# Attention with both head pairs' scores and masks in one piece, and earlier routing in the first feed-forward layer

## The diff under test

The mask's and the bf16 identity's tiles get a second part, so that the mask is added by matmuls over 64 partitions, two for each head; heads 0 and 1 lie on the two halves of the array. Both pairs' scores stand between `turn_prob` 1 and 2. The routing inside attention goes from 4 to 3 steps per slot, and its counting, ranking and scatter start three slots later. In the first feed-forward layer the sparse chunks' routing goes from 3 to 4 steps per slot, and starts earlier; the scatter starts at slot 50 for 58.

```diff
-A_ROUTE, A_COUNT, A_PLAN, A_RANK, A_DISPATCH = 14, 44, 45, 48, 49
-A_HEAD, A_MIX = 47, 55
+A_ROUTE, A_COUNT, A_PLAN, A_RANK, A_DISPATCH = 14, 47, 48, 51, 52
+A_HEAD, A_MIX, A_ROUTING = 47, 57, 3
...
-                for h in range(2):
-                    diagonal = scores[pair][h][:, :].rearrange("p (a n) -> p a n", a=2)[:, :, 0:P]
-                    mm = nc.tensor.matmul(diagonal, w["ident_b"][:, :], w["mask"][:, :], start=False, stop=True)
+                for part in range(2):
+                    for h in range(2):
+                        side_rows = slice(h * HD, (h + 1) * HD)
+                        diagonal = scores[pair][h][:, :].rearrange("p (a n) -> p a n", a=2)[:, :, 0:P]
+                        mm = nc.tensor.matmul(diagonal, w["ident_b"][side_rows, part, :], w["mask"][side_rows, part, :],
+                                              start=False, stop=(part == 1))
                 mm.then_inc(scores_done, 1)
...
                 if soft:
                     turn_prob(c, k - 1, 0, live)
+                if soft:
+                    turn_prob(c, k - 1, 1, live)
                 if live:
                     score(c, k, 0)
+                    score(c, k, 1)
                 if soft:
-                    turn_prob(c, k - 1, 1, live)
                     turn_prob(c, k - 1, 2, live)
                 if k % QUADS == 1 and k // QUADS + 1 < NB:
                     turn_xn(c, k)
                 if k % QUADS == 1 and k >= LEAD_A:
                     turn_y(c, k)
-                if live:
-                    score(c, k, 1)
                 in_k_bank(c, k)
                 if soft:
                     weigh_values(c, k - 1, live, last)
...
-                    m = 4 * (k - 2 * QUADS * q_.sparse - A_ROUTE)
-                    for i in range(max(m, 0), min(m + 4, SPARSE_STEPS)):
+                    m = A_ROUTING * (k - 2 * QUADS * q_.sparse - A_ROUTE)
+                    for i in range(max(m, 0), min(m + A_ROUTING, SPARSE_STEPS)):
                         route(q_, i)
...
-FIRST_AT = {1: 3, 2: 12, 3: 20, 4: 28, 5: 36, 6: 47, 7: 76}
-COUNT_AT, PLAN_AT, PLACE_AT, PLACE_GAP, WEIGH_AT = 50, 51, 56, 5, 62
-SCATTER_AT = [58 + (5 * i) // 2 for i in range(2 * SPARSE * CT)]
-CLEAR_AT = tuple(range(16, 52, 3))
+FIRST_AT = {1: 3, 2: 10, 3: 16, 4: 22, 5: 28, 6: 45, 7: 76}
+COUNT_AT, PLAN_AT, PLACE_AT, PLACE_GAP, WEIGH_AT = 41, 42, 48, 5, 56
+SCATTER_AT = [50 + (5 * i) // 2 for i in range(2 * SPARSE * CT)]
+CLEAR_AT = tuple(range(13, 49, 3))
...
-                        for i in route_steps(at, q_, g, 3):
+                        for i in route_steps(at, q_, g, 4 if q_.n <= DENSE + 1 else 3):
                             route(q_, i)
```

More of the change, by code:

```diff
@@ L205, in count @@
             pe.wait_ge(route_step, steps_before(order, last + 1))
-            pe.wait_ge(w["padded"], 1)
+            pe.wait_ge(w["padded"], 4)
             take_misc(count_read, 1)
@@ L396, in plan @@
             elif i == 2:
-                dve.wait_ge(w["padded"], 1)
+                dve.wait_ge(w["padded"], 4)
                 ins = V.tensor_copy(scan[:, 0, PAD:], b.cnt_p[:, :])
@@ L1538, in routing @@
                 for q_ in later:
-                    m = 4 * (k - 2 * QUADS * q_.sparse - A_ROUTE)
-                    for i in range(max(m, 0), min(m + 4, SPARSE_STEPS)):
+                    m = A_ROUTING * (k - 2 * QUADS * q_.sparse - A_ROUTE)
+                    for i in range(max(m, 0), min(m + A_ROUTING, SPARSE_STEPS)):
                         route(q_, i)
-                m = 4 * (k - A_HEAD)
-                for i in range(max(m, 0), min(m + 4, DENSE_STEPS) if m >= 0 else 0):
+                m = A_ROUTING * (k - A_HEAD)
+                for i in range(max(m, 0), min(m + A_ROUTING, DENSE_STEPS) if m >= 0 else 0):
                     route(head, i)
@@ L1727, in ffn_first @@
         with ExitStack() as room:
-            two = two_parts(room, nc, "f1_", 0, {10: 1, 54: 2, 83: 3}, 3)
+            two = two_parts(room, nc, "f1_", 0, {10: 1, 53: 2, 83: 3}, 3)
             d = dense_buffers(room, nc, "f1_", b)
@@ L1947, in _ @@
             nc.gpsimd.iota(w["tile_i"][:, :], [[P, CT]], base=0, channel_multiplier=CHUNK).then_inc(const_step, 1)
-            nc.gpsimd.memset(w["mask"][:, :], 0.0).then_inc(const_step, 1)
-            nc.gpsimd.memset(w["ident_b"][:, :], 0.0).then_inc(const_step, 1)
+            nc.gpsimd.memset(w["mask"][:, :, :], 0.0).then_inc(const_step, 1)
+            nc.gpsimd.memset(w["ident_b"][:, :, :], 0.0).then_inc(const_step, 1)
             pool.wait_ge(const_step, 9)
             nc.gpsimd.affine_select(out=w["before"][:, :], in_=w["before"][:, :], compare_op=ALU.is_gt, fill=0.0,
-                                    base=0, pattern=[[1, P]], channel_multiplier=-1)
@@ L1953, in _ @@
[L1953 to L1959, removed]
+                                    base=0, pattern=[[1, P]], channel_multiplier=-1).then_inc(const_step, 1)
@@ new lines, in _ @@
+            nc.gpsimd.tensor_copy(w["tile_no"][:, :], w["tile_i"][:, :]).then_inc(const_step, 1)
+            pool.wait_ge(const_step, 11)
+            done = 11
+            for side in range(2):
+                for part in range(2):
+                    mask = w["mask"][side * HD:(side + 1) * HD, part, :].rearrange("p (a b) -> p a b", a=2)
+                    nc.gpsimd.affine_select(out=mask, in_=mask, compare_op=ALU.is_ge, fill=MASKED, base=part * HD,
+                                            pattern=[[0, 2], [-1, P]], channel_multiplier=1).then_inc(const_step, 1)
+                    pool.wait_ge(const_step, done + 1)
+                    ident = w["ident_b"][side * HD:(side + 1) * HD, part, :]
+                    nc.gpsimd.affine_select(out=ident, in_=ident, compare_op=ALU.not_equal, fill=1.0, base=part * HD,
+                                            pattern=[[-1, P]], channel_multiplier=1)\
+                        .then_inc(w["padded"], 1)
+                    done += 1
+                    pool.wait_ge(w["padded"], 2 * side + part + 1)
@@ L2251, in macaron @@
         w["gw"], w["bias"], w["ident"] = sb("gw", [P, E]), sb("gate_bias", [P, E]), sb("ident", [P, P])
-        w["ident_b"], w["mask"] = sb("ident_b", [P, P], BF16), sb("mask", [P, 2 * P], BF16)
+        w["ident_b"], w["mask"] = sb("ident_b", [P, 2, P], BF16), sb("mask", [P, 2, 2 * P], BF16)
         w["ones"], w["before"] = sb("ones", [P, P], BF16), sb("before", [P, P], BF16)
```

## The computation

```python
x = x + 0.5 * ffn(layernorm(x))      # 64 experts + 1 shared, top 8 of 64 within 4 of 8 groups
x = x + attn(layernorm(x))
x = x + 0.5 * ffn(layernorm(x))

def attn(x):                          # H = 16 heads, K = V = 64, M = 256 tokens per row
    Q, Kt, Vt = (einsum('bmd,hdk->bhmk', x, P) for P in (P_q, P_k, P_v))
    logits = einsum('bhmk,bhnk->bhmn', Q, Kt) / sqrt(64)
    logits = where(causal, logits, -inf)
    o = einsum('bhmn,bhnv->bhmv', softmax(logits), Vt)
    return einsum('bhmv,hdv->bmd', o, P_o)

def ffn(x):                           # sum over experts of w_dense[e] * (silu(x@wg) * (x@wu)) @ wd, + the shared expert
    ...
```

## Baseline

| what | value |
|---|---|
| time, median of 3 runs | 1602.76 us (1602.5 to 1604.09) |
| the profiled execution: its time, its span | 1606.79 us, 1605.1 us |
| busy share of the span | PE 93%, PEld 65%, DVE 75%, ACT 49%, POOL 45% |
| attention, first to last mask matmul | 534.8 to 1116.3 us |
| busy in 700 to 800 us (attention) | PE 97.57, DVE 89.17, ACT 74.54 us |
| busy in 380 to 400 us (dense part to quads) | PE 7.62, POOL 17.28 us |
| granted clock of PE in 360 to 380, 380 to 400, 400 to 420, 420 to 440 us | 1.00, 0.78, 0.79, 1.00 |
| last scatter (L492) of the second feed-forward layer | starts at 1188.5 us |

### Profiler output for the unedited kernel

The page is one execution under the profiler, slowest core; times in us unless marked ns, Lnnn a source line. Parts: engine busy times, 40 slices in busy tenths (PEclk is TensorE's granted clock), DMA queues, the critical chain, the costliest instruction groups (busy, mean ns, idle before and its releaser), DMA issues. The chain is left out here.

```text
span 1605.1 us, 28294 instructions
## 1 busy us (share of the span) xinstructions
PE 1489.7 (93%) x9013; PEld 1039.0 (65%) x9013; DVE 1203.4 (75%) x3461; ACT 788.4 (49%) x2179; POOL 720.0 (45%) x1093
## 2 busy tenths in 40 slices
PE   5899989996999899999999998988999999998998
PEld 2346656664888677777777776666446886445665
DVE  4699988774574588989898988655587854887776
ACT  2344323222455577777777776666323553332222
POOL 1000088887232243333333205655760223878860
PEclk9999999998999899999999999999999999999999
DMA  9987655652887100000000001111554785665773
GB/s 186 208 244 214 165 127 147 151 150 65 217 224 205 45 25 25 23 25 22 23 24 23 16 1 34 47 37 37 147 126 126 214 229 145 140 152 135 159 160 75
DMA packets 202048, 181.36 MB, mean 113 GB/s; under 512 B 39409, under 2 KB 154289, under 8 KB 201905
## 3 DMA queue, kind: packets, MB, share of 16 engines
q1 hardware_dynamic: 175056, 132.34, 34.8%
q0 software_dynamic: 16384, 33.59, 7.4%
q10 hardware_dynamic: 10464, 13.63, 2.5%
HBM read 121.83 MB, written 57.67 MB: 112 GB/s over the span
## 5 line engine op out<-in xcount | busy, mean ns | idle before, releaser
L904 ACT ACTIVATE f_hid<-banks 128x512 f32<-128x512 f32 (+1 forms) x264 | 157.6, 597 | 452.6 <-PE banks L864 221.0
L492 POOL DMA_INDIRECT x_rows<-r_xk,r_idx x256 | 260.3, 1017 | 142.5 <-issue 52.6
L876 PE MATMUL banks<-f_hid,wd 128*128 128x512 f32 x528 | 276.4, 608 | 16.5 <-DVE f_hid L955 16.3
L942 DVE TENSOR_TENSOR f_hid<-banks,f_hid 128x512 f32<-128x512 f32 (+1 forms) x264 | 181.5, 688 | 98.4 <-ACT f_hid L904 88.3
L528 POOL DMA_INDIRECT a_g<-y_rows,r_idx x128 | 127.8, 998 | 238.9 <-ACT a_probT L1463 95.3
L859 PE MATMUL banks<-r_xT_d,gu 128*128 128x512 f32 (+1 forms) x396 | 195.0, 620 | 4.7 <-DMA wd<-in_L_ffn_We_down 3.1
L955 DVE TENSOR_TENSOR f_hid<-f_mix_wide,f_hid 128x512 f32<-128x512 f32 x256 | 176.2, 688 | 28.0 <-DMA f_mix_wide<-mix_rows 24.5
L862 PE MATMUL banks<-f_x_high,gu_low 128*128 128x512 f32 x330 | 190.5, 577 | 0.0
L1463 ACT COPY a_probT<-banks 128x512 f32<-128x512 f32 x192 | 106.4, 588 | 104.0 <-PE banks L1326 103.2
L876 PEld LDWEIGHTS banks<-f_hid,wd 128*128 128x128 f32 x528 | 100.2, 193 | 88.1 <-issue 46.7
L528 POOL DMA_INDIRECT f_g<-y_rows,r_idx x128 | 129.0, 1008 | 35.8 <-issue 20.7
(11 more groups left out here) (252 smaller groups left out, 3248.7 us busy)
## 6 DMA issues: line engine op xcount, KB each, us to landing
f_mix_wide<-mix_rows SPq DMA_DIRECT2D x124, 512.0 KB
x_rows<-zero ACTq DMA_DIRECT2D x12, 1024.0 KB, 5.6
f1q_xq<-x_rows SPq DMA_DIRECT2D x48, 256.0 KB, 3.3
y_rows<-f1q_yq SPq DMA_DIRECT2D x48, 256.0 KB, 2.7
f2q_xq<-x_rows SPq DMA_DIRECT2D x48, 256.0 KB, 3.2
y_rows<-f2q_yq SPq DMA_DIRECT2D x48, 256.0 KB, 2.4
x_rows<-r_xk,r_idx POOLq DMA_INDIRECT x256
wd<-in_L_ffn_We_down SPq DMA_DIRECT2D x7, 512.0 KB, 10.7
```

The costliest lines, as they stand in the source:

```text
L492: nc.gpsimd.indirect_dma_start(x_rows[:, :], bass.IndirectOffsetOnAxis(ap=b.idx[:, f, CT * k + t, j:j + 1], axis=0), b.xk[:, k, t, :], Non ...
L876: mm = nc.tensor.matmul(acc[:, :], w["wd"][0:rows, 2 * p, :], d.hid[0:rows, g % HIDS, :], start=(p == 0), stop=(p == PAIRS))
L904: nc.scalar.activation(d.hid[0:rows, g % HIDS, :], gate_bank[g % 3][0:rows, :], ACT.Silu)\
L942: nc.vector.tensor_tensor(d.hid[0:rows, g % HIDS, :], up_bank[g % 3][0:rows, :], d.hid[0:rows, g % HIDS, :], ALU.mult).then_inc(gated, 1)
```

## Forecast, written ahead of the run

The prediction took PE to hold the chain in attention and summed 1603 + 16 (attention) - 11 (first feed-forward layer) + 4 (second layer) = 1612 us, range 1594 to 1628 us, with a chance of 0.62 for slower.

## Measured

The edit cost 1.2% of the run time.

The changed kernel takes 1624.29 us (median of 9 runs, 1617.79 to 1630.25), the kernel before 1603.58 us (10 runs, 1600.98 to 1605.44): a ratio of 1.0124, 95% interval 1.0106 to 1.0142. It is slower by about 21 us. The spans of the two profiled executions, 1605.1 and 1625.3 us, differ by 20.2 us.

The account below looks back on a forecast made before the run.

Parts of the forecast that it names:

- Attention, forecast +16 us: In attention, joined scores delay the weighing of the values; about 0.25 us left in each of 64 slots, +16 us.
- The shift itself: In each attention slot, the last third of the transposes and the weighing of the values start 0.8 us later.
- the turns that fill the gap: In attention, small transposes of the row's input and output fill PE's idle time, giving back about 0.24 us a slot.
- the time in which PE had already waited for DVE: In attention, PE's earlier waits for DVE, 15.4 us in 44 slots, give back most of 0.35 us a slot.
- the routing's smaller portions: In attention, routing in smaller portions helps the give-back from PE's waits for DVE; no size of its own.
- In the last slots: Late attention slots, within the forecast of about 0.25 us lost in each of 64 slots.
- First feed-forward layer, forecast -11 us: First layer: scatter eight slots earlier removes PE's token wait and its clock sag, less routing's cost; net -11 us.
- PE's wait for tokens that POOL scatters: In the first feed-forward layer, the 14.6 us wait goes because the scatter starts eight slots earlier.
- The denser routing: First layer: routing moves into a stretch where DVE and PE are busy 39.0 and 39.2 of 40 us; 6 us lost.
- The clock: In the first feed-forward layer, PE's clock sags after the token wait; removing the wait saves some 3 us.
- Second feed-forward layer, forecast +4 us: Second layer's scatter starts later, 18 more lists fall behind attention, and it may end after the dense chunk: +4 us.
- The strongest way to the other side: Joined scores save more, DVE's waits swallow the rest; attention level, only first layer's 14.6 us counts: 1590 us; faster 0.26.

## Looking back

### Why the prediction was wrong

The direction was forecast, slower, and the measured 1624 us lies within the stated range; but the forecast of 1612 us had 9 us of a loss of 20.7 us. It was a sum of three terms.

**Attention, forecast +16 us, measured +26 us (24.2 us in slots 1 to 46, 1.8 us behind them).** A slot is the time from one weighing of the values to the next. The mechanism was read rightly. With both pairs' scores ahead of the last third of the transposes, nothing covers ScalarE's two copies, and PE idles up to 1.16 us before the weighing of the values; over the whole attention the page shows 60.5 us of it, for 2.7 us before. This is the main cause of the measured outcome. It is shown both ways: the new order alone, put on the old kernel, cost 41.3 us in 46 slots and made the kernel 2.74% slower; the changed kernel with the old order was 1.26% faster than the kernel before; and with the new order kept but the values copied ahead of the last third on ScalarE, 20.9 us came back of the 26.0 us in 46 slots by which the new order is longer than the old, all else equal. The Trainium skill says in "TensorE: Matmul & The Clock Gate", section "Architectural detail: the array is 16× 32×32, not 1× 128×128", that ScalarE and VectorE take their instructions strictly in order; the trace agrees, as the values' copy, whose input had long been there, ran only behind the copy of the last third (632.75 behind 632.27 us).

The shift itself was sized well: forecast 0.8 us a slot, measured 0.87 us (a plain slot of 8.44 us became 9.31). The step that failed is what comes back of it. The forecast let 0.24 us a slot come back by the turns that fill the gap and most of 0.35 us by the time in which PE had already waited for DVE, 0.55 us together, and left 0.25 us for every slot. Measured in 46 slots: a shift of 0.87 us in each would be 40.0 us, and 24.2 us are left, so 15.8 us or 0.34 us a slot came back, and 0.53 us stayed.

By kind of slot, the 26 plain ones of 46 gave nothing back: they lost 0.89 us each (8.48 to 9.37 us). The 12 longer ones, mostly with turns, gave back 7.6 us; the turns had been put at 11 us (46 times 0.24). The eight held by DVE gave back 8.8 us, a part of which is the routing's smaller portions (with the old order these eight take 8.95 us with the smaller portions and 9.75 without); the waits for DVE had been put at 14 us (46 times 0.31). There was less of these waits than the forecast's average said. The 15.4 us in 12 of 44 slots included 6.4 us in four slots behind the 46th, in which counting, ranking and scatter run. Within the 46 slots (waits of the kernel before in 546 to 953.7 us: total, times, longest) there were:

```profile
PE banks L1288 <- DVE a_oT L1573: 8.9, 8, 1.2
```

That is 0.19 us a slot for 0.35, all of it in eight slots, and of its wait a slot can give back no more than the 0.87 us of its shift. A plain slot has no wait to give. On the contrary, four plain slots went to 9.71 us, past the floor of 9.31, and four of the eight to 9.83 us, by short waits for DVE. The routing's smaller portions aren't the reason: the new order alone, with the old routing, lengthens the same four plain slots (9.95 us beside a floor of 9.57). They help, as forecast: with the old order they save 4.4 us in 46 slots.

In the last slots the forecast had about +4 us, and the profiled execution shows +1.8. So small a difference means nothing: this stretch took 170.0 us before and 171.7 us after, and 171.3 to 181.0 us in single executions of the four other kernels.

**First feed-forward layer, forecast -11 us, measured -5.7 us in the profiled execution.** PE's wait for tokens that POOL scatters fell from 14.6 to 6.0 us, not to nothing. The denser routing, put at 6 us, had the first sparse part ready at 385.2 for 382.4 us, 2.8 us later. In the changed kernel's trace POOL stood still for 7.72 us in the scatter. Two other kernels with the same first layer (the changed kernel with the old order, and with the values copied early) had no gap above 2.77 us, a wait of 0.3 us, and attention 10.7 and 12.5 us earlier than before; there the sparse part was ready 5.8 and 3.6 us later. The clock had been put at 3 us. PE's mean granted clock in 400 to 420 us, behind the wait, was 0.79 of full speed before (a mean between its levels of 1.2 and 2.4 GHz), 0.97 in the changed kernel and 1.00 in those two. From the ready sparse part to attention those two were 16.5 and 16.1 us shorter, of which the wait gives 14.3, so some 2 us are left for the clock; the changed kernel was 8.6 us shorter, which is the wait alone. So the forecast was right for a scatter that runs through. Whether the gap is in other executions of the changed kernel isn't known.

**Second feed-forward layer, forecast +4 us, measured 0.** The last scatter starts at 1236.4 us for 1188.5, 48 us later where attention is only 20 us later, but the first tokens loaded back are not due before 1249.9 us, and the slack holds; the stretch from the last weighing to the end is 481.4 us in both.

The strongest way to the other side had been that the joined scores save more than counted and DVE's waits swallow the rest. The joined scores save something, 0.26 us a slot against full-array masks in the same order (9.31 for 9.57 us), but that was already in the 0.8 us, and DVE's waits in the 46 slots were 8.9 us against a shift of 40.0.

### What to carry to other kernels

When work is moved in an engine's order, look at what it covered where it stood: here a second engine's two copies. From the start of the last third's transposes to the weighing it is 1.8 us before and after, wherever the scores stand. The fix belongs on the engine that is waited for: one copy moved ahead of another gave back 20.9 us of the 26.0 us that the order cost.

An expected give-back is to be taken slot by slot and capped at the shift. A wait of 15.4 us that sits in 12 of 44 slots isn't 0.35 us in each: here 8.9 us in eight slots were all that the first 46 had, and the 26 plain slots gave nothing back.

### What the runs showed of the hardware

Ahead of a full-array mask that comes behind matmuls on the array's halves, the weight load stands idle: 42.9 us in 128 times in the kernel before, 0.34 us each. With half-array masks it is 2.0 us in 4 times, for twice as many loads (idle time of the mask's line, before and after):

```profile
  issue: 42.9, 128
```

```profile
  issue: 2.0, 4
```

The Trainium skill says in "TensorE: Matmul & The Clock Gate", section "Step-by-step: what each phase is for", that PE pulls weight loads ahead of running matmuls when the row groups don't conflict or the load goes to the background weight buffer. The counts agree with the first condition: with the mask on the halves its loads are hardly ever held behind the scores' matmuls.

Still, that alone is worth nothing in this kernel, because the next full-array load then waits in its turn. With the half-array masks alone, the idle time ahead of the transposes' weight loads in 600 to 1000 us rose from 2.1 us in 11 times to 11.8 us in 55 (before, then with those masks), and the plain slot was 8.49 us for 8.44:

```profile
PEld banks L1326 <- issue: 2.1, 11, 0.3
```

```profile
PEld banks L1329 <- issue: 11.8, 55, 0.7
```

Only with half-array work on both sides of the mask did they pay, 9.31 for 9.57 us.
